# Recurrence: PSUM homes for gate, product and totals, a conditioning product in four column groups, and another order of the weight work

### What does this kernel compute?

```python
def step(h, z_t):                                   # L0_cond, 64 steps here
    gate = sigmoid(h @ Wh.T + z_t @ Wz.T + b)
    h_new = tanh(h * leak + gate * z_t)             # leak = 1 - alpha
    return h_new, h_new

ada = t_emb @ w_ada + b_ada                         # (rows, 6 * 256)
# beside it: 127-level weights of the L0_ffn, 32-blocks of the L1_ffn weight,
# the joined product w_f1 @ w_f2 and b_f1 @ w_f2 of the second layer
```

### What was edited?

The gate and product of half 0 and the totals of both halves get homes in the unused columns of the PSUM tile of their step; half 1 keeps gate and product in SBUF, in one buffer each. The conditioning product goes from 12 steps with one matmul each, 16 partitions of output by 256 columns, to 4 steps with four matmuls each, one for each group of 32 output partitions by 192 columns; its bias is loaded to match. GpSimd's rounding moves between its two leak products, VectorE's copies out of PSUM become ScalarE's, between sigmoid and tanh, and the steps of the weight work move.

```diff
-    BIAS_AT = 17
-    W12_STEPS = [t for t in range(ADA_AT + 12, T) if ...][:4 * FC]
+    MAX_AT, GATE_AT, DOWN_AT = 4, 18, 42
+    SUM_ADA = (17, 18, 19)
+    DOWN_MAXIMA = (20, 21, 22, 23)
+    MX_AT = 26
+    BIAS_AT = 42
+    ADA_TILES, ADA_STEPS = 4, 4
+    W12_AT = 18
+    W12_STEPS = [t for t in range(W12_AT, T) if ...][:4 * FC]
...
+        def gate(t, c):
+            return gate1[:, :] if c else gsum[t % 2][0][:, P:2 * P]
+        def drive(t, c):
+            return drive1[:, :] if c else gsum[t % 2][0][:, 2 * P:3 * P]
+        def total(t, c):
+            return gsum[t % 2][c][:, 3 * P:4 * P]
...
             def ada(n):
-                r, half, kc = n // 4, n % 4 // 2, n % 2
-                at = r * 512 + half * D
-                last = nc.tensor.matmul(turned[r % 2][0:OWN_B, half * D:(half + 1) * D], k["condt"][:, kc, 0:OWN_B], wada[:, kc, at:at + D],
-                                        start=(kc == 0), stop=(kc == C - 1))
+                half, kc = n // 2, n % 2
+                cols = slice(half * (AW // 2), (half + 1) * (AW // 2))
+                for j in range(ADA_TILES):
+                    last = nc.tensor.matmul(turned[0][32 * j:32 * (j + 1), cols], k["condt"][:, kc, 0:32], wada[:, kc, j * AW + cols.start:j * AW + cols.stop],
+                                            start=(kc == 0), stop=(kc == C - 1))
...
         (ScalarE)
-                    nc.scalar.activation(gate[:, c, :], gsum[t % 2][c][:, 0:P], ACT.Sigmoid).then_inc(gate_ready[c], 1)
+                    nc.scalar.activation(gate(t, c), gsum[t % 2][c][:, 0:P], ACT.Sigmoid).then_inc(gate_ready[c], 1)
+                if t >= 38:
+                    keep_weights(t)
                 for c in range(C):
                     act.wait_ge(total_ready[c], t + 1)
-                    nc.scalar.activation(state(t, c), total[:, c, :], ACT.Tanh).then_inc(h_ready[c], 1)
+                    nc.scalar.activation(state(t, c), total(t, c), ACT.Tanh).then_inc(h_ready[c], 1)
...
         (GpSimd, in the loop over c)
                     pool.tensor_scalar(hleak[:, c, :], state_in(t, c), k["leak"][:, c:c + 1], 0.0, ...)
+                    if c == 0 and GATE_AT <= t < GATE_AT + 4 * IC:
+                        gate_weights(t)
+                    if c == 0 and DOWN_AT <= t < DOWN_AT + 8:
+                        down_weights(t)
                 gated_x(pool, t, 1)
-                if 16 <= t < 16 + 4 * IC:
-                    gate_weights(t)
-                if 40 <= t < 48:
-                    down_weights(t)
...
         (VectorE)
-                    nc.vector.tensor_tensor(total[:, c, :], drive[:, c, :], hleak[:, c, :], ALU.add).then_inc(total_ready[c], 1)
+                    nc.vector.tensor_tensor(total(t, c), drive(t, c), hleak[:, c, :], ALU.add).then_inc(total_ready[c], 1)
...
-                if t >= 38:
-                    keep_weights(t)
```

More of the change, by code:

```diff
@@ L121, in recurrence @@
     ADA_AT = 10
-    BIAS_AT = 17
-    W12_STEPS = [t for t in range(ADA_AT + 12, T) if t not in TURN_GATE and t not in TURN_DOWN and t not in (TURN_MX, SPREAD_DOWN)][:4 * FC]
+    MAX_AT, GATE_AT, DOWN_AT = 4, 18, 42
[5 more added lines that the diff above has]
+    W12_AT = 18
+    W12_STEPS = [t for t in range(W12_AT, T) if t not in TURN_GATE and t not in TURN_DOWN and t not in (TURN_MX, SPREAD_DOWN)][:4 * FC]
     DH = INNER // 2
@@ L141, in recurrence @@
         wada = m.sb("wada", [P, C, 6 * D])
-        bada = spare[0:OWN_B, GATE + GATE // 2:2 * GATE]
-        gout = m.sb("gout", [OWN_B, 6 * D])
+        AW = 6 * D // ADA_TILES
+        bada = spare[:, GATE + GATE // 2:GATE + GATE // 2 + AW]
+        gout = m.sb("gout", [P, AW])
+        ada_one = m.sb("ada_one", [P, 2])
         b1c = m.sb("b1c", [P, FC])
@@ L156, in recurrence @@
         b0_parts = m.sb("b0_parts", [P, D], BF16)
-        gate = m.sb("gate", [P, C, P])
-        drive = m.sb("drive", [P, C, P])
+        gate1 = m.sb("gate1", [P, P])
+        drive1 = m.sb("drive1", [P, P])
         hleak = m.sb("hleak", [P, C, P])
-        total = m.sb("total", [P, C, P])
         hmax = m.sb("hmax", [P, 2 * H])
@@ L170, in recurrence @@
         leak_ready = m.sem("leak_ready")
+        ones_ready = m.sem("ones_ready")
         h_ready = [m.sem(f"h_ready{c}") for c in range(C)]
@@ L241, in load_modulation @@
                 sp.dma_start(wada[:, :, :], dr["L1_cond_w_ada"].rearrange("(c p) n -> p c n", p=P)).then_inc(loaded["ada"], 16)
-                sp.dma_start(bada[:, :], dr["L1_cond_b_ada"].rearrange("(a n) -> a n", a=1).broadcast_to([OWN_B, 6 * D])).then_inc(loaded["ada"], 16)
+                for j in range(ADA_TILES):
+                    sp.dma_start(bada[32 * j:32 * (j + 1), :], dr["L1_cond_b_ada"].rearrange("(a n) -> a n", a=ADA_TILES)[j:j + 1, :].broadcast_to([32, AW])).then_inc(loaded["ada"], 16)
             def load_down():
@@ L311, in _ @@
                     sp.wait_ge(g_ready, ADA_PARTS)
-                    sp.dma_start(k["g_dram"], gout[:, :]).then_inc(g_stored, 16)
+                    for j in range(ADA_TILES):
+                        sp.dma_start(k["g_dram"][:, j * AW:(j + 1) * AW], gout[32 * j:32 * j + OWN_B, :]).then_inc(g_stored, 16)
             sp.wait_ge(loaded["keep"], (KEEP + 1) * 16)
-            sp.wait_ge(g_stored, 16)
+            sp.wait_ge(g_stored, ADA_TILES * 16)
         @block.tensor
@@ L340, in ada @@
             def ada(n):
-                r, half, kc = n // 4, n % 4 // 2, n % 2
+                half, kc = n // 2, n % 2
+                cols = slice(half * (AW // 2), (half + 1) * (AW // 2))
                 if n == 0:
-                    pe.wait_ge(loaded["ada"], 2 * 16)
-                if r >= 2 and n % 4 == 0:
-                    pe.wait_ge(g_ready, r - 1)
-                at = r * 512 + half * D
-                last = nc.tensor.matmul(turned[r % 2][0:OWN_B, half * D:(half + 1) * D], k["condt"][:, kc, 0:OWN_B], wada[:, kc, at:at + D],
-                                        start=(kc == 0), stop=(kc == C - 1))
-                if n % 4 == 3:
+                    pe.wait_ge(loaded["ada"], (1 + ADA_TILES) * 16)
+                for j in range(ADA_TILES):
+                    last = nc.tensor.matmul(turned[0][32 * j:32 * (j + 1), cols], k["condt"][:, kc, 0:32], wada[:, kc, j * AW + cols.start:j * AW + cols.stop],
+                                            start=(kc == 0), stop=(kc == C - 1))
+                if n == ADA_STEPS - 1:
                     last.then_inc(ada_ready, 1)
@@ L412, in _ @@
                     drive_in(t + 1)
-                if 0 <= t - ADA_AT < 4 * ADA_PARTS:
+                if 0 <= t - ADA_AT < ADA_STEPS:
                     ada(t - ADA_AT)
@@ L431, in _, with keep_weights @@
             nc.scalar.preload_act_table(ACT.Sigmoid)
+            def keep_weights(t):
+                for at, (v, cc) in TURN_GATE.items():
+                    for half in range(2):
+                        if t == at + 1 + half + cc:
+                            r = slice(half * 3 * P, (half + 1) * 3 * P)
+                            act.wait_ge(w_turned, 2 * v + cc + 1)
+                            nc.scalar.activation(k["wgt"][:, v, cc, r], turned[cc][:, :].bitcast(BF16)[:, r], ACT.Copy).then_inc(w_kept, 1)
+                if t in (55, 56):
+                    act.wait_ge(w_turned, 5)
+                    a, b = (0, 2) if t == 55 else (2, 3)
+                    nc.scalar.activation(k["wdt"][:, a:b, :], turned[0][:, :].bitcast(BF16)[:, a * D:b * D].rearrange("p (c n) -> p c n", n=D), ACT.Copy).then_inc(w_kept, 1)
+                elif t in (57, 58):
+                    act.wait_ge(w_turned, 6)
+                    a, b = (3, 5) if t == 57 else (5, 6)
+                    nc.scalar.activation(k["wdt"][:, a:b, :], turned[1][:, :].bitcast(BF16)[:, (a - 3) * D:(b - 3) * D].rearrange("p (c n) -> p c n", n=D), ACT.Copy).then_inc(w_kept, 1)
+                elif t in (60, 61):
+                    act.wait_ge(w_turned, 7)
+                    cc = t - 60
+                    nc.scalar.activation(k["wmt"][:, cc, :], turned[0][:, cc * D:(cc + 1) * D], ACT.Copy).then_inc(w_kept, 1)
+                elif t in (T - 2, T - 1):
+                    act.wait_ge(w12_ready, 1)
+                    mc = t - (T - 2)
+                    nc.scalar.activation(k["w12g"][:, mc, :], pw[mc][:, :], ACT.Copy).then_inc(w12_kept, 1)
             for t in range(T):
@@ L447, in gated_x @@
                 engine.wait_ge(total_ready[c], t)
-            engine.tensor_tensor(drive[:, c, :], gate[:, c, :], x_step(t, c), ALU.mult).then_inc(drive_ready[c], 1)
+            engine.tensor_tensor(drive(t, c), gate(t, c), x_step(t, c), ALU.mult).then_inc(drive_ready[c], 1)
         @block.gpsimd
@@ L468, in _ @@
             pool.memset(k["bg"][:, :], 0.0).then_inc(ident_ready, 1)
+            pool.memset(ada_one[:, :], 0.0).then_inc(ones_ready, 1)
+            for j in range(4):
+                pool.wait_ge(ones_ready, j + 1)
```

(38 more changed lines are left out.)

### What does the profiler show before the change?

One profiled execution on the slowest core, in us unless ns is written; L12 is line 12 of the kernel. 1 busy time (PEld: TensorE's weight loads), 2 busy tenths in 40 slices (PEclk: granted clock), 3 DMA queues, 4 the chain that ended last, 5 costly groups with the idle time before them and its releaser, 6 DMA issues. The chain is left out here.

```text
span 451.2 us, 8609 instructions; the slowest of 8 cores (446.3 to 451.2 us)
## 1 busy us (share of the span) xinstructions
PE 383.9 (85%) x2649; PEld 268.8 (60%) x2659; DVE 345.7 (77%) x907; ACT 254.0 (56%) x737; POOL 250.1 (55%) x471
## 2 busy tenths in 40 slices
PE   4989999999999997799999894755988777887785
PEld 4878778888998996233333341422545566754464
DVE  2466688887667566489999998597598798999883
ACT  1343333444444333899899983314437787787861
POOL 2444467877665444089999972465351441364670
PEclk9999999999999999899999996766889998999899
DMA  7996222223331000670000000039000000000002
GB/s 186 285 296 183 71 70 72 56 51 104 112 102 59 2 1 0 129 154 1 1 0 2 1 0 0 1 80 184 16 1 1 3 2 1 1 2 0 0 28 69
DMA packets 21873, 26.26 MB, mean 58 GB/s; under 512 B 2593, under 2 KB 17186, under 8 KB 21826
## 3 DMA queue, kind: packets, MB, share of 16 engines
q1 hardware_dynamic: 21552, 25.70, 21.9%
q10 hardware_dynamic: 274, 0.00, 0.0%
HBM read 24.55 MB, written 1.15 MB: 57 GB/s over the span
## 5 line engine op out<-in xcount | busy, mean ns | idle before, releaser
L337 PE MATMUL s_gsum<-k_hs,k_w0t 128*128 128x128 f32 x512 | 79.9, 293 | 0.0
L323 PE MATMUL s_gsum<-k_hs,k_w0t 128*128 128x128 f32 x504 | 73.0, 288 | 3.4 <-ACT k_hs L440 3.2
L323 PEld LDWEIGHTS s_gsum<-k_hs,k_w0t 128*128 128x128 f32 x504 | 61.1, 191 | 20.1 <-ACT k_hs L440 19.3
L337 PEld LDWEIGHTS s_gsum<-k_hs,k_w0t 128*128 128x128 f32 x512 | 68.9, 196 | 1.6
L437 ACT ACTIVATE s_gate<-s_gsum 128x128 f32<-128x128 f32 x128 | 32.1, 277 | 61.0 <-PE s_gsum L323 60.9
L499 POOL TENSOR_SCALAR s_hleak<-k_hs,k_leak 128x128 f32<-128x128 f32 x126 | 50.4, 409 | 21.8 <-ACT k_hs L440 19.7
L440 ACT ACTIVATE k_hs<-s_total 128x128 f32<-128x128 f32 x128 | 34.6, 304 | 49.1 <-DVE s_total L668 48.0
L890 ACT ACTIVATE k_rows<-a_pg,k_wxscale 128x512 f32<-128x512 f32 x88 | 58.9, 697 | 4.5 <-PE a_pu L848 3.2
L448 DVE TENSOR_TENSOR s_drive<-s_gate,k_hs 128x128 f32<-128x128 f32 x64 | 18.9, 296 | 49.7 <-ACT s_gate L437 42.9
L448 POOL TENSOR_TENSOR s_drive<-s_gate,k_hs 128x128 f32<-128x128 f32 x64 | 29.3, 457 | 48.6 <-ACT s_gate L437 36.3
L668 DVE TENSOR_TENSOR s_total<-s_drive,s_hleak 128x128 f32<-128x128 f32 x128 | 50.8, 434 | 2.8 <-DVE s_drive L448 0.4
(11 more groups left out here) (365 smaller groups left out, 745.7 us busy)
## 6 DMA issues: line engine op xcount, KB each, us to landing
k_hs<-in_x_turned_dram SPq DMA_DIRECT2D x16, 512.0 KB, 4.7
k_rows<-g_rows SPq DMA_DIRECT2D x12, 512.0 KB, 12.1
s_wada<-in_L_cond_w_ada_dram SPq DMA_DIRECT2D x1, 1536.0 KB, 10.7
k_rows<-in_L_cond_w_f_dram SPq DMA_DIRECT2D x1, 1024.0 KB, 12.0
k_rows<-n_L_cond_w_f_turned_dram SPq DMA_DIRECT2D x1, 1024.0 KB, 7.3
k_xm<-in_x_own_dram SPq DMA_DIRECT2D x1, 1024.0 KB, 7.0
out_dram<-t_qbd SPq DMA_DIRECT2D x4, 256.0 KB, 2.3
k_rows<-in_L_ffn_w_down_dram SPq DMA_DIRECT2D x1, 704.0 KB, 17.5
```

The source lines that it names most:

```text
L323: last = nc.tensor.matmul(gsum[t % 2][c][:, 0:P], k["w0t"][:, kc, c * P:(c + 1) * P], state_in(t, kc), start=False, stop=(kc == C - 1))
L337: nc.tensor.matmul(gsum[t % 2][c][:, 0:P], k["w0t"][:, C + kc, c * P:(c + 1) * P], x_step(t, kc), start=False, stop=False)
```

### How fast was the old version?

| what | value |
|---|---|
| time, median of 3 runs | 452.42 us |
| the profiled execution's own time | 453.06 us |
| its span on the slowest core (core 4) | 451.2 us |
| PE, PEld, DVE, ACT, POOL busy | 85%, 60%, 77%, 56%, 55% of the span |
| first tanh of a step starts, four places of the trace | 17.50, 40.57, 73.75, 179.37 us |
| PE busy in 100 to 120 us, 160 to 180 us | 20.00 and 18.06 us of 20 |
| granted TensorE clock in 20 to 180 us | 1.00 |

### What was predicted before the run?

Half 0's chain of 64 recurrent steps was taken to bound the recurrence, with TensorE limiting the gain. Gains of 4.4, 4 and 2.4 less 1 us, minus 0.4 for copies, made about 9 us: 443.4 us, range 436 to 449.

### What happened to the run time?

Run time went down by 3.1%.

The changed kernel takes 438.22 us (median of 4 runs, 437.55 to 438.64), against 452.43 us for the kernel before on the same chip. The ratio is 0.9685, with a 95% interval of 0.9668 to 0.9702: 14.2 us less. The clock plays no part in the recurrence, where the granted TensorE clock was 1.00, its higher level, in both kernels, and the two dies stand alike (434.9 and 434.3 us after, 449.2 and 449.5 before).

A forecast was written before the change was run, and what follows sets the result against it.

The forecast's parts named there:

- a loss that was forecast: Recurrence, copies moved from VectorE to ScalarE: they fit the idle 0.72 us ahead of the tanh or nearly; minus 0.4 us.
- a gain behind the recurrence: After the recurrence: the prediction said nothing there gives time back, so no gain was counted.
- two engines that share a path to SBUF: First sum, half 0: VectorE slowed beside GpSimd's product, both operands in SBUF; about 0.5 us, estimated 0.3 with PSUM.
- a product in the hidden layer: VectorE with one operand from PSUM: 512 columns cost 679 ns, not slowed though GpSimd is nearly never idle.
- The chain's gain per step: Half 0's sum and tanh in the recurrence: 0.2 to 0.25 us a step; about 20 free steps at 0.22, 4.4 us.
- half 1 does not bind: Recurrence: half 1 has about 0.25 us in hand, since TensorE does four matmul instructions of half 0 first.
- TensorE's limit: 32 joined-weight steps and eight with transposes: TensorE has no idle row, so gain is only 0.1 us each, 4 us.
- 2.4 us of delay before and 1 us kept: Conditioning product: lengthens twelve steps by 0.2 us, 2.4 us; with four column groups in four steps, 1 us stays.
- The forecast's way to a slower kernel: Column groups run serially, PSUM operands cost VectorE 0.1 us more per product and sum; near 455 us; slower 0.10.

### Why was the prediction right, and which of its terms were too small?

The forecast was 443.4 us, 436 to 449, faster at 0.85; measured were 438.22 us. The direction, the mechanism and the place were right, and the gain was forecast at 9 us where it was 14.2: the gains in the free steps and in the steps that TensorE limits were put too small, a loss that was forecast did not come, and a gain behind the recurrence was put at nothing.

**The main cause.** In the kernel before, VectorE's sum of half 0 took 0.55 us in 57 of 64 steps (core 4) because GpSimd multiplied half 1 beside it while both operands of the sum lay in SBUF; with the product of half 0 in PSUM it takes 0.30 us. Three runs show it. With the PSUM homes alone, put into the kernel before, the kernel took 444.28 us instead of 452.85, which is 8.6 of the 14.2 us. With that one product put back into SBUF in the changed kernel, the sum took 0.57 to 0.58 us and the kernel 446.57 us. With everything in SBUF but GpSimd held back until the sum was done, the sum took 0.29 us. The prediction argued this from two engines that share a path to SBUF and from a product in the hidden layer that reads one operand from PSUM and is not slowed; that held.

The Trainium skill, page "SBUF — State Buffer", sections "Who interferes with whom" and "Summary: rules for kernel authors", says that a VectorE instruction with two SBUF inputs contends with a GpSimd instruction that reads SBUF, and that the second one to issue is blocked until the first finishes. The traces agree for the sum: in the kernel before, GpSimd's product ran from 29.68 to 30.13 us and the sum, started at 29.73, ended only at 30.28 (29.73 plus 0.55), behind it; started 0.20 us behind the product it took 0.40 us, and again ended 0.15 us behind it. The product kept its 0.45 us. In the first step, where the sum started 0.15 us ahead (13.96 and 14.11), it took 0.29 us and the product 0.46, so there no wait of the second one is to be seen.

**The chain's gain per step, too small.** Forecast were 0.2 to 0.25 us in a free step; measured were 0.29 us (2.55 to 2.26). The prediction took the first sum to last about 0.5 us, from where the tanh started, while its own row, read apart from the second sum, has 0.55. The sigmoid of half 0, which now writes to PSUM, is 0.015 us shorter, and that was not counted. Over the 20 free steps of the changed kernel (steps without weight work on TensorE) this is 5.8 us where 4.4 were forecast. That half 1 does not bind held, with little to spare: in the changed kernel its tanh starts 0.44 us behind that of half 0, whose four weight loads take TensorE 0.52 us.

**TensorE's limit, right in kind, too tight in size.** Forecast were 0.1 us in each of 40 steps with joined products or transposes, 4 us; measured were 5.14 us over 35 steps that nearly all carry such work, 0.147 each, which is 5.9 us for 40. The prediction took a matmul row without idle time as a full engine. But that row of joined matmuls runs past the start of the next (122.62 plus 0.60 is 123.22, against 123.06), so its end frees nothing, and the recurrent weight loads still waited 0.25 us there for the state. After the change they do not wait and the step takes 2.44 us, and with the joined matmuls cut to 4 of 32 steps the kernel took 432.99 us and the steps so relieved 2.27 us: the limit is TensorE's own work.

**The conditioning product, right in kind, its worth somewhat too large.** Forecast were 2.4 us of delay before and 1 us kept. Before, the twelve steps with that product took 33.18 us, which is 2.6 us more than twelve at 2.55; 0.36 of it is one step of 3.09 us whose cause is not shown. After, the four conditioning steps take 2.66 us each, 0.40 more than a free one, 1.6 us in all, so the term is worth 1.0 us and not 1.4. The 2.66 us do not depend on the chain: with gate, product and totals back in SBUF these four steps take the same. Steps set free are therefore worth more to a faster chain: over those twelve steps the new product and order of the weight work bring 2.0 us with the old homes (1.6 without the step of 3.09) and 3.4 with the new ones. The forecast's sum holds this, as it counts the freed steps among its 20 free ones.

The forecast's way to a slower kernel, column groups one behind the other and 0.1 us more of VectorE for each PSUM operand, did not come about. Eight instructions of 192 columns hold TensorE for 0.46 us, where two of 256 columns held it for 0.53; one behind the other at that rate they would take some 1.6 us, an estimate from these rows. VectorE's product of half 0 takes 0.300 us with PSUM against 0.296 in SBUF, and the sum 0.30 against the 0.29 it took in SBUF with GpSimd held back. The Trainium skill, page "TensorEngine Tiling (Array Packing)", section "Tiling Modes", says that tiles of the array work in parallel and that a change of the tiling mode drains TensorE. The first half agrees with the 0.46 us; whether a drain is part of the 0.40 us by which these steps are longer, no run here separates.

**The copies moved to ScalarE, and the end of the recurrence.** The loss of 0.4 us that was forecast is not to be found: in a step that has one, the copy of 0.48 us ends before the tanh can start (108.95 plus 0.48 is 109.43, tanh at 109.51), and the tanh of half 0 follows the start of its sum by 0.33 us in all 64 steps. Instead something was gained where nothing was forecast, behind the last tanh: 1.5 us in the mean over the cores. Some 0.5 us of it is seen, as VectorE no longer copies 512 columns (0.69 us) between its last steps and the maximum that the next stage needs: from the last tanh of half 0 to the reciprocal of the scale it took 4.38 us before and 3.90 after (core 5 of both). By one execution each the gain goes with the new order of the work and not with the homes: behind the last tanh the mean over the cores was 271.29 us before, 270.95 with the PSUM homes alone and 269.27 with everything but the homes. The other 1 us is not explained, and the cores of one run scatter by more than that there.

The terms as measured are 13.3 us in the recurrence and 1.5 us behind it in the mean over the cores. Their sum of 14.8 us stands against the 14.2 us by which the slowest core's time fell. In the forecast's own terms the recurrence gains 5.8 us in the free steps, 5.9 in the steps that TensorE limits and 1.0 with the conditioning product, 12.7 us together, where 4.4, 4 and 1.4 less 0.4 for the copies were forecast, 9.4; on core 4 the recurrence gained 13.0.

### What carries over to other kernels?

Where VectorE has two SBUF operands and GpSimd works beside it, look at each instruction's own duration, not at a pair's mean: a sum that costs 0.28 us in one half and 0.55 in the other is waiting inside the instruction, and no idle time shows it. Moving one operand to PSUM removes that wait without taking an instruction away. When the chain gets faster, ask which steps another engine already fills: work moved out of such steps is worth more after the chain has been shortened (3.4 us here) than before (1.6 to 2.0).

### What did the runs show of the hardware that was not expected?

Between the sum and GpSimd's product the contention is one-sided: the product, which starts first, takes 0.45 us with and without the sum beside it, and the sum alone pays, inside its own row, which ends 0.15 us behind the product's. GpSimd is not spared everywhere: in one step of the kernel before (78.28 us) its product took 0.63 us beside two multiplications of VectorE with both inputs in SBUF, the first of which had started 0.31 us ahead of it. ScalarE's tanh is 0.027 us shorter with its operand in PSUM (0.304 to 0.277), and the sigmoid 0.015 us shorter with its result there (0.277 to 0.262). VectorE, on the other hand, pays little for reading and writing PSUM: the product of half 0 takes 0.300 us there against 0.296 in SBUF, and the sum 0.30 against 0.28 to 0.29 in SBUF without GpSimd beside it.
